# A recurrent block with two layer norms: one product to a slot, x loaded later, a shorter prologue, and a root on a pair

## The chip, the cores and the metric

The kernel runs on one core of a Trainium2 chip. The metric is the device time of one execution in microseconds; a kernel's time is the median of its runs. Engines: TensorE (PE; PEld is its weight load), VectorE (DVE), ScalarE (ACT), GpSimd (POOL) and SyncE (SP), which only issues transfers here.

## The reference

```python
def layernorm(x):                       # over the last axis, eps 1e-5, no gain, no bias
    return (x - mean(x)) / sqrt(var(x) + 1e-5)

# x: (8, 512, 128)   batch, sequence, model
u  = x @ Wi.T + bi
sp = x @ Ws.T + bs
for t in range(512):                    # the recurrence, for 8 sequences at once
    state = tanh(state @ A.T + u[t] @ B.T) + sp[t]
    y[t]  = state @ C.T
x = layernorm(x + y @ Wo.T + bo)
# gated feed-forward, integer weights times 1/127, hidden size 384
x = layernorm(x + (silu(x @ wg.T) * (x @ wu.T)) @ wd.T)
```

## The kernel before

**Folding.** With h = tanh of step t, state = h + sp, so the argument of the next tanh is z = A h + (A Ws) x of the step before + (B Wi) x + a constant. The prologue multiplies the weights (`BWi_T`, `AWs_T`, `WoC_T`, `mix_x_T`) and the biases (`z_col`, spread to `z_wide`, and `out_bias`) on the chip. VectorE copies each product out of PSUM and counts `folded`.

**Blocks and slots.** The 512 steps are cut into 32 blocks (`NBLK`) of `STEPS` = 16 steps; a block has 16 steps x 8 sequences = 128 columns (`BLK`). One step is a slot: `chain_step` waits for the last tanh (`h_ready`) and adds A h (8 columns) to the part of z that already lies in the PSUM bank `pre[parity]`; ScalarE's `chain_tanh` reads it and writes 8 columns of `h`. Between two chain steps TensorE is given other products of 128 columns, written out by hand in `period` (L341 to L369). Every product goes through `mm` (L269 to L275), which splits it into four column groups; in fp32 each group is two matmuls with their loads, so a product is 8 + 8 instructions, all of them on L273.

**What a period does.** While block k is stepped through, its period makes `pre` for block k+1 (`pre_x`, `pre_prev_x`, `pre_bias`), finishes the mix of block k-1 (`mix_h`; its norm is `norm1`), turns that x1 (`turn_x1`), makes `gate` and `up` of block k-1 (3 tiles each) and `residual` and `down` of block k-2, whose norm is `norm2`; `mix_bias` and `mix_x` are the first two parts of the mix of block k. Slots before: 0 mix_h; 1 to 3 pre; 4 residual; 5 to 7 down; 8 turn_x1; 9 mix_bias and mix_x; 10 to 12 gate; 13 to 15 up. ScalarE puts the gate tanhs behind steps 13 to 15. VectorE's order in a period is norm1(k-1), copy_x1T(k-1), norm2(k-2), hidden(k-1). Block 0 has a period of its own (L394 to L426) with the rest of the folding in it; block 1's has no down work (`down_job=False`). Blocks 2 to 31 are a loop of two periods on TensorE (L429); VectorE's loop begins with block 4, ScalarE's with block 2. In places without a product, `keep_warm` multiplies bf16 zeros into `warm_ps`.

**The front.** SP issues the weights, then x in pieces: blocks 0, 1, 2 to 7, and from L168 blocks 8 to 31 (1536 KB), ahead of its loop of stores. TensorE's order ahead of step 0's z is L376 to L389. For block 0 the columns below `HEAD` are made apart in `pre[1]`, with `bi_head` and `bs_head` from GpSimd.

**A norm.** `ln_stats`, `ln_moments`, `ln_half` (nh = -(var + eps)/2), `ln_guess` (a first r by integer arithmetic), three Newton steps of `ln_square` (t = r nh r, L493) and `ln_improve` (r = (t + 1.5) r, L500), and `ln_out`. Each operation waits for the one before on `dve_step`.

**The tail.** After the last tanh: mix_h, a filler, residual and down of block 30, eight fillers, turn_x1 of block 31, gates and ups in six banks of their own, residual and down of block 31 and the last norm2. VectorE interleaves norm1(31) with norm2(30) (L614 to L635).

Of the kernel before, what the change touches and what calls it, by code (L numbers as in the profile page):

```python
# [39 lines left out]
WARM = 384  # L40
COLS = 32
HEAD = 32


def post_ln_recurrent_block(nc, x_t, w_chain, w_out, bo_row, w_gate_up, w_down, out):
# [5 lines left out]
    with ctx:  # L51
# [44 lines left out]
        rs = sb("rs", [BLK, 2, 3])  # L96
# [25 lines left out]
        last_gate = [pre[0], pre[1], gate_ps]  # L122
        last_up = [up_ps, mix_bank[0], mix_bank[1]]
# [30 lines left out]
        def _(sp):  # L154
# [12 lines left out]
            a, b = X_CHUNKS[3]  # L167
            sp.dma_start(x_sb[:, a:b], x_t[:, a:b]).then_inc(x_loaded[3], 16)  # L168
# [62 lines left out]
        def _(act):  # L231
# [35 lines left out]
        def _(pe):  # L267
# [66 lines left out]
            def down(k, j, tile=0):  # L334
# [6 lines left out]
            def period(k, parity, down_job=True):  # L341
                for i in range(STEPS):
                    chain_step(k, i, parity)
                    if not down_job and 4 <= i < 8:
# [4 lines left out]
                    if i == 1:  # L349
                        pre_x(k + 1, 1 - parity)  # L350
                    if i == 2:
                        pre_prev_x(1 - parity)
                    if i == 3:
                        pre_bias(1 - parity)
                    if i == 4 and down_job:
                        residual(k - 2)
                    if 5 <= i < 5 + HT and down_job:
                        down(k - 2, i - 5)
                    if i == 8:
                        turn_x1(k - 1, 1 - parity)  # L360
                    if i == 9:
                        mix_bias(parity)
                        mix_x(parity)
                    if i == 10 and not down_job:
                        pe.wait_ge(weights_ready, 2)
                    if 10 <= i < 10 + HT:
                        gate(k - 1, i - 10)
                    if 13 <= i < 13 + HT:
                        up(i - 13)  # L369
# [302 lines left out]
```

## Time and profile before

| | us |
|---|---|
| median of 3 runs | 302.70 (302.11 to 302.83) |
| the profiled execution | 301.32 |
| its span, first to last instruction | 299.6 |
| PE, PEld, DVE, ACT busy in the span | 266.9, 130.5, 190.5, 108.8 |

The page comes from one profiled execution. Matmuls are pipelined, so a busy PE is not PE at its peak: the record of one matmul reaches into the next. The chain that ended last tells which engine's work set the end. In the timeline "idle before" is what the engine did not do ahead of a row, with what ended it; "issue" means that nothing in the profile explains it. Granted clock is 1.0 for TensorE's full clock.

### The profile page before, as it was taken

Reading aid. Unit: us, or ns where it says so; the run is one execution under the profiler, and the core shown is the slowest. Engines: PE = TensorE matmul, PEld = TensorE weight load, DVE = VectorE, ACT = ScalarE, POOL = GpSimd, SP = SyncE. Lnnn points to the kernel's source line nnn. Section 1 sums busy time; section 2 is a strip of 40 time slices with the busy share of each in tenths; the row PEclk is TensorE's granted clock in tenths of the full one; section 3 lists DMA queues with packets and bytes.
Section 4 is the critical chain, followed back from the end, with each engine's and each line's share of the span. In section 5 each row is a group of like instructions: output and inputs, shape, how many; then the busy total and the mean of one; then the engine's idle time right before and its main releaser. Section 6 shows DMA issues by size and latency. Waiting matters only on the chain.

```text
span 299.6 us, 21055 instructions
## 1 busy us (share of the span) xinstructions
PE 266.9 (89%) x8738; PEld 130.5 (44%) x8738; DVE 190.5 (64%) x814; ACT 108.8 (36%) x610; POOL 11.8 (4%) x44
## 2 busy tenths in 40 slices
PE   8799999999999999999999999999999999999983
PEld 5444444444444444444444444444444444444442
DVE  1234766676676667667666766766676676667675
ACT  2233333333333333333333333333333333333310
POOL 3000000000000000000000000000000000000000
PEclk9979999999999999999999999999999999999999
DMA  4800000000000000000000000000000000000000
GB/s 92 321 8 4 15 11 9 0 9 9 9 9 9 9 0 9 9 9 9 9 9 0 9 9 9 9 9 9 0 9 9 9 9 9 9 0 9 9 12 18
DMA packets 6063, 5.37 MB, mean 18 GB/s; under 512 B 673, under 2 KB 5666, under 8 KB 5922
## 3 DMA queue, kind: packets, MB, share of 16 engines
q1 hardware_dynamic: 5762, 5.05, 5.4%
q8 instruction: 10, 0.16, 0.2%
q10 hardware_dynamic: 288, 0.13, 0.2%
q14 instruction: 3, 0.02, 0.0%
HBM read 3.08 MB, written 2.10 MB: 17 GB/s over the span
## 4 chain that ended last, share of the span: by engine, by line
PE 61%; ACT 26%; issue 10%; DVE 2%; DVEq 0%
ACT h L241 26%; PE pre_odd L273 25%; PE pre_even L273 25%; PE mix_even L273 3%; PE mix_odd L273 3%; PE warm_ps L273 3%; PE down_ps L273 2%; DVE rs L493 0%; PE gate_ps L273 0%; PE up_ps L273 0%; DVE rs L500 0%; DVE stats L470 0%; DVE gt L531 0%; DVE mv L476 0%; DVE rs L481 0%
## 5 line engine op out<-in xcount | busy, mean ns | idle before, releaser
L241 ACT ACTIVATE h<-pre_odd 128x8 f32<-128x8 f32 x259 | 46.1, 178 | 87.7 <-PE pre_odd L273 87.7
L241 ACT ACTIVATE h<-pre_even 128x8 f32<-128x8 f32 x252 | 44.8, 178 | 87.4 <-PE pre_even L273 87.4
L273 PE MATMUL pre_odd<-h,wc 128*32 128x8 f32 x2072 | 64.7, 187 | 12.5
L273 PEld LDWEIGHTS pre_odd<-h,wc 128*32 128x32 f32 x2072 | 41.1, 108 | 79.4 <-ACT h L241 77.6
L273 PE MATMUL pre_even<-h,wc 128*32 128x8 f32 x2016 | 62.9, 186 | 13.3 <-issue 1.8
L273 PEld LDWEIGHTS pre_even<-h,wc 128*32 128x32 f32 x2016 | 39.8, 108 | 77.8 <-ACT h L241 74.3
L493 DVE SCALAR_TENSOR_TENSOR rs<-rs 128x1 f32<-128x1 f32 x192 | 42.1, 219 | 6.8
L531 DVE SCALAR_TENSOR_TENSOR gt<-th,gate_ps 128x384 f32<-128x384 f32 x31 | 17.2, 554 | 34.0 <-ACT th L246 34.0
L273 PE MATMUL down_ps<-wd,hid 128*32 128x128 f32 x768 | 38.2, 274 | 0.5 <-DVE hid L535 0.5
L273 PE MATMUL gate_ps<-x_T,wgu 128*32 128x128 f32 x752 | 38.1, 274 | 0.0
L273 PE MATMUL up_ps<-x_T,wgu 128*32 128x128 f32 x752 | 38.0, 274 | 0.0
L500 DVE SCALAR_TENSOR_TENSOR rs<-rs 128x1 f32<-128x1 f32 x192 | 30.5, 159 | 6.5
L246 ACT ACTIVATE th<-gate_ps 128x128 f32<-128x128 f32 x94 | 25.5, 271 | 0.0
L211 POOL COPY x_blk<-x_sb 128x136 f32 (+1 forms) x32 | 9.7, 302 | 261.1 <-PE mix_even L273 133.7
L535 DVE TENSOR_TENSOR hid<-gt,up_ps 128x384 f32<-128x384 f32 x31 | 17.2, 553 | 1.1
L273 PEld LDWEIGHTS down_ps<-wd,hid 128*32 128x32 f32 x768 | 15.9, 113 | 0.9 <-DVE hid L535 0.8
L273 PEld LDWEIGHTS gate_ps<-x_T,wgu 128*32 128x32 f32 x752 | 15.5, 113 | 0.0
L273 PEld LDWEIGHTS up_ps<-x_T,wgu 128*32 128x32 f32 x752 | 15.5, 113 | 0.0
L476 DVE BATCH_NORM_AGGREGATE mv<-stats 128x2 f32<-128x6 f32 x64 | 11.6, 182 | 6.0
L524 DVE COPY x_T<-mix_even 128x128 f32<-128x128 f32 x16 | 4.7, 291 | 16.5 <-PE mix_even L273 16.5
L273 PE MATMUL warm_ps<-warm 128*32 128x384 bf16 (+3 forms) x176 | 13.7, 382 | 1.3 <-DVE warm L560 1.3
L506 DVE TENSOR_SCALAR y<-down_ps,mv,rs 128x128 f32<-128x128 f32 x32 | 13.1, 410 | 1.5
(100 smaller groups left out, 233.1 us busy)
## 6 DMA issues: line engine op xcount, KB each, us to landing
out<-y SPq DMA_DIRECT2D x32, 64.0 KB, 1.6
x_sb<-x_t SPq DMA_DIRECT2D x1, 1536.0 KB, 10.1
x_sb<-x_t SPq DMA_DIRECT2D x1, 384.0 KB, 4.7
wgu_int<-w_gate_up SPq DMA_DIRECT2D x1, 384.0 KB, 4.6
wd_int<-w_down SPq DMA_DIRECT2D x1, 192.0 KB, 5.4
wc<-w_chain SPq DMA_DIRECT2D x1, 128.0 KB, 2.5
wo<-w_out SPq DMA_DIRECT2D x1, 128.0 KB
wc<-w_chain ACTq DMA_DIRECT2D x1, 65.0 KB, 2.6
```

The lines of the kernel that those rows point to most:

```text
L211: nc.gpsimd.tensor_copy(x_blk[:, parity, :], x_sb[:, bass.ds(k * BLK - BATCH, BATCH + BLK)]).then_inc(x_blk_ready, 1)
L241: nc.scalar.activation(h[:, parity, i * BATCH:(i + 1) * BATCH], z(k, i, parity), TANH).then_inc(h_ready, 1)
L246: nc.scalar.activation(th[:, j, :], gate_ps[:, j * BLK:(j + 1) * BLK], TANH, scale=0.5).then_inc(th_ready, 1)
L273: last = nc.tensor.matmul(out[c:c + COLS, :], lhsT[:, c:c + COLS], rhs, start=start, stop=stop, skip_group_check=True)
L476: return signal(nc.vector.bn_aggr(mv[:, n, :], stats[:, n, :]))
L493: return signal(nc.vector.scalar_tensor_tensor(out=t, in0=r, scalar=nh, in1=r, op0=ALU.mult, op1=ALU.mult))
L500: return signal(nc.vector.scalar_tensor_tensor(out=r, in0=t, scalar=1.5, in1=r, op0=ALU.add, op1=ALU.mult))
L506: nc.vector.tensor_scalar(dst, v, mean, r, ALU.subtract, ALU.mult).then_inc(done, 1)
L524: nc.vector.tensor_copy(x1_T[:], x1T(parity)).then_inc(x1T_copied, 1)
L531: gated = signal(nc.vector.scalar_tensor_tensor(out=gt[:], in0=th[:], scalar=1.0, in1=tiles(gate_ps), op0=ALU.add, op1=ALU.mult))
L535: nc.vector.tensor_tensor(hid[:], gt[:], tiles(up_ps), ALU.mult).then_inc(hid_ready, 1)
```

## The change

- **Period.** mix_h 0, residual 1, down 2 to 4, pre_x 5, turn_x1 6, pre_prev_x 7, gate 0 and gate 1 in slot 8, gate 2 in slot 9, up 10 to 12, pre_bias 13, mix_bias 14, mix_x 15. The gate tanhs stand behind steps 10 to 12. In block 1 the fillers stand in slots 1 to 4, 512 columns each, instead of 384 + 192 in slots 4 to 7.
- **x.** The stores of blocks 0 and 1 are written out ahead of SP's loop and the last two behind it; the 1536 KB of x are issued behind block 1's store.
- **Prologue.** The folding of the biases (two products of one column) and the head's other products no longer stand ahead of step 0's z. HEAD is 40 columns. Block 0 has fillers in slots 3, 8, 10 and 13 only, its products are spread over the other slots.
- **Root.** The pair (r, nh r) is kept side by side: t = (nh r) r is a plain product, and one operation multiplies both by (t + 1.5). There is one operation more per norm.
- **Tail.** Three fillers go; block 31's residual and down write the bank `warm_ps`; VectorE's interleaving is written anew.

```diff
-WARM = 384
+WARM = 512
-HEAD = 32
+HEAD = 40
...
+        last_down = warm_ps
...
-            a, b = X_CHUNKS[3]
-            sp.dma_start(x_sb[:, a:b], x_t[:, a:b]).then_inc(x_loaded[3], 16)
...
-            with nc.sync.Fori(0, NBLK // 2) as j:
+            store(0, 0)
+            store(1, 1)
+
+            a, b = X_CHUNKS[3]
+            sp.dma_start(x_sb[:, a:b], x_t[:, a:b]).then_inc(x_loaded[3], 16)
+            with nc.sync.Fori(1, NBLK // 2 - 1) as j:
                 store(j * 2, 0)
                 store(j * 2 + 1, 1)
+            store(LAST - 1, 0)
+            store(LAST, 1)
...
-                    if ffn and 13 <= i < 13 + HT:
-                        gate_tanh(k - 1, i - 13)
+                    if ffn and 10 <= i < 10 + HT:
+                        gate_tanh(k - 1, i - 10)
...
-            mm(down_ps[:, 0:1], A_T, bs_col, start=True, stop=False)
-            mm(down_ps[:, 0:1], B_T, bi_col, start=False, stop=True).then_inc(products, 1)
-
-            pe.wait_ge(head_ready, 2)
+
+            pe.wait_ge(head_ready, 1)
             mm(z(0, 0, 0), B_T, bi_head[:, 0:BATCH], start=True, stop=False)
-            mm(pre[1][:, BATCH:HEAD], B_T, bi_head[:], start=True, stop=False)
-            mm(pre[1][:, BATCH:HEAD], A_T, bs_head[:], start=False, stop=False)
             pe.wait_ge(folded, 1)
             pe.wait_ge(x_loaded[0], 16)
             mm(z(0, 0, 0), BWi_T, x_sb[:, 0:BATCH], start=False, stop=True).then_inc(z_ready, 1)
-            mm(pre[1][:, BATCH:HEAD], BWi_T, x_sb[:, BATCH:HEAD], start=False, stop=False)
+            mm(pre[1][:, BATCH:HEAD], BWi_T, x_sb[:, BATCH:HEAD], start=True, stop=False)
+            mm(pre[1][:, BATCH:HEAD], B_T, bi_head[:], start=False, stop=False)
+            pe.wait_ge(head_ready, 2)
+            mm(pre[1][:, BATCH:HEAD], A_T, bs_head[:], start=False, stop=False)
...
                 chain_step(0, i, 0)
-                keep_warm(WARM)
-                if i in (8, 11, 14):
-                    keep_warm(192)
+                if i in (3, 8, 10, 13):
+                    keep_warm(WARM)
                 if i == 1:
                     mm(pre[0][:, HEAD:BLK], BWi_T, x_sb[:, HEAD:BLK], start=True, stop=False)
+
+                    mm(down_ps[:, 0:1], A_T, bs_col, start=True, stop=False)
+                    mm(down_ps[:, 0:1], B_T, bi_col, start=False, stop=True).then_inc(products, 1)
...
             mix_h(1)
-            keep_warm(512)
             residual(LAST - 1)
...
-            keep_warm(512)
-            residual(LAST)
+
+            mm(last_down[:, 0:D], x1_T[:], ident[:], start=True, stop=False)
             for j in range(HT):
-                down(LAST, j, tile=j)
+                down(LAST, j, tile=j, down_ps=last_down)
...
+            def ln_first(n, before):
+
+                mean, var, nh, r, t = scratch(n)
+                dve.wait_ge(dve_step, before)
+                signal(nc.vector.scalar_tensor_tensor(out=t, in0=r, scalar=nh, in1=r,
+                                                      op0=ALU.mult, op1=ALU.mult))
+                return signal(nc.vector.tensor_tensor(rs[:, n, 2:3], nh, r, ALU.mult))
+
             def ln_square(n, before):
...
+                return signal(nc.vector.tensor_tensor(t, rs[:, n, 2:3], r, ALU.mult))
+
+            def ln_improve_pair(n, before):
+                mean, var, nh, r, t = scratch(n)
+                dve.wait_ge(dve_step, before)
+                return signal(nc.vector.scalar_tensor_tensor(
+                    out=root_pair(n), in0=t.to_broadcast([BLK, 2]), scalar=1.5, in1=root_pair(n),
+                    op0=ALU.add, op1=ALU.mult))
...
-                at = ln_guess(n, ln_half(n, ln_moments(n, at)))
-                for _ in range(NEWTON):
-                    at = ln_improve(n, ln_square(n, at))
-                return at
+                at = ln_first(n, ln_guess(n, ln_half(n, ln_moments(n, at))))
+                at = ln_improve_pair(n, at)
+                at = ln_improve_pair(n, ln_square(n, at))
+                return ln_improve(n, ln_square(n, at))
...
-            first = ln_improve(0, ln_square(0, first))
-            first = ln_square(0, first)
+            first = ln_improve_pair(0, ln_first(0, first))
             dve.wait_ge(down_ready, LAST)
             w = down_ps[:, 0:D]
-            second = ln_stats(w, 1)
+            other = ln_stats(w, 1)
+            first = ln_square(0, first)
+            other = ln_moments(1, other)
+            first = ln_improve_pair(0, first)
+            other = ln_half(1, other)
+            first = ln_square(0, first)
+            other = ln_guess(1, other)
             first = ln_improve(0, first)
...
+            other = ln_first(1, other)
             ln_out(x1[:, 1, :], v, 0, first, x1_ready)
```

## Rows read from the trace of the kernel before

**Rows 1.** The page, part 4: the chain that ended last, shares of the span
```profile
PE 61%; ACT 26%; issue 10%; DVE 2%; DVEq 0%
```

**Rows 2.** The timeline, TensorE's matmuls: start us, us, engine, operation, out<-in, count
```profile
152.29 0.25 PE L273 MATMUL pre_even<-h,wc 128*32 128x8 f32 x8
152.38 0.41 PE L273 MATMUL mix_even<-out_bias,row 128*32 128x128 f32 x8
152.60 0.40 PE L273 MATMUL mix_even<-mix_x_T,x_blk 128*32 128x128 f32 x8
152.84 0.25 PE L273 MATMUL pre_even<-h,wc 128*32 128x8 f32 x8
...
286.52 0.25 PE L273 MATMUL pre_odd<-h,wc 128*32 128x8 f32 x8
```

**Rows 3.** The timeline, the front of the kernel
```profile
4.35 0.51 PEld L273 LDWEIGHTS down_ps<-wc 128*32 128x32 f32 x16
4.43 0.29 DVE L563 COPY prev_x_T<-gate_ps 128x128 f32<-128x128 f32 x1 [3.23 <-PE gate_ps L273]
...
4.74 0.22 PEld L273 LDWEIGHTS mix_even<-bi_head,wc 128*32 128x32 f32 x8
...
5.06 0.22 PEld L273 LDWEIGHTS mix_even<-x_sb,prev_x_T 128*32 128x32 f32 x8
...
5.68 0.20 PEld L273 LDWEIGHTS pre_odd<-h,wc 128*32 128x32 f32 x8 [0.18 <-ACT h L241]
...
6.29 0.24 PE L273 MATMUL pre_odd<-h,wc 128*32 128x8 f32 x8
```

**Rows 4.** The timeline, TensorE's two waits for issue (idle before in brackets)
```profile
9.07 0.11 PEld L273 LDWEIGHTS pre_odd<-z_wide,ident 128*32 128x32 f32 x1 [0.23 <-issue]
...
15.00 0.21 PE L273 MATMUL pre_even<-h,wc 128*32 128x8 f32 x4 [1.83 <-issue]
```

**Rows 5.** Stretches: us, busy us (and count) by engine, granted clock, DMA share, GB/s
```profile
9.07:15.00 5.93, 4.03 (x131) 2.26 (x128) 1.59 (x5) 1.24 (x7) 0.30 (x1) 1.00 0.79 319
16.08:19.50 3.42, 3.42 (x96) 1.65 (x96) 2.33 (x11) 1.03 (x6) 0.00 (x0) 0.54 0.02 5
```

**Rows 6.** DMA queues, 10 to 13 us: packets, MB, share of 16 engines
```profile
q1 hardware_dynamic: 141, 1.22, 98.0%
```

**Rows 7.** DMA queues, 100 to 280 us, all that is listed
```profile
q1 hardware_dynamic: 3024, 1.38, 2.7%
```

**Rows 8.** The timeline, ScalarE's tanh of the recurrence behind the long wait
```profile
15.30 0.18 ACT L241 ACTIVATE h<-pre_even 128x8 f32<-128x8 f32 x1 [2.38 <-PE pre_even L273]
...
16.98 0.18 ACT L241 ACTIVATE h<-pre_odd 128x8 f32<-128x8 f32 x1 [0.41 <-PE pre_odd L273]
...
19.95 0.18 ACT L241 ACTIVATE h<-pre_odd 128x8 f32<-128x8 f32 x1 [0.42 <-PE pre_odd L273]
```

**Rows 9.** The page, part 5: VectorE's one-element steps, busy us, mean ns | idle before
```profile
L493 DVE SCALAR_TENSOR_TENSOR rs<-rs 128x1 f32<-128x1 f32 x192 | 42.1, 219 | 6.8
...
L500 DVE SCALAR_TENSOR_TENSOR rs<-rs 128x1 f32<-128x1 f32 x192 | 30.5, 159 | 6.5
```

**Rows 10.** The timeline, the last block's work behind the last tanh
```profile
287.07 0.43 PE L273 MATMUL mix_odd<-WoC_T,h 128*32 128x128 f32 x8
...
288.27 0.29 DVE L470 BATCH_NORM_STATS2 stats<-mix_odd 128x6 f32<-128x128 f32 x1
...
290.62 0.41 DVE L506 TENSOR_SCALAR x<-mix_odd,mv,rs 128x128 f32<-128x128 f32 x1
...
291.08 0.16 PEld L273 LDWEIGHTS mix_odd<-ident,x 128*32 128x32 f32 x8 [0.58 <-DVE x L506]
...
291.58 0.29 DVE L524 COPY x_T<-mix_odd 128x128 f32<-128x128 f32 x1
...
292.42 0.28 ACT L246 ACTIVATE th<-pre_even 128x128 f32<-128x128 f32 x1 [5.23 <-PE pre_even L273]
...
292.82 0.28 DVE L540 SCALAR_TENSOR_TENSOR gt<-th,pre_even 128x128 f32<-128x128 f32 x1
```

More of the change, by code:

```diff
@@ L95, in post_ln_recurrent_block @@
         mv = sb("mv", [BLK, 2, 2])
-        rs = sb("rs", [BLK, 2, 3])
+        rs = sb("rs", [BLK, 2, 4])
         pre = [bank("pre_even"), bank("pre_odd")]
@@ L332, in residual, with down @@
                 mm(down_ps[:, 0:D], x1_T[:], ident[:], start=True, stop=False)
-            def down(k, j, tile=0):
+            def down(k, j, tile=0, down_ps=down_ps):
                 pe.wait_ge(hid_ready, k + 1 + tile)
@@ L343, in period @@
                     chain_step(k, i, parity)
-                    if not down_job and 4 <= i < 8:
+                    if not down_job and 1 <= i < 5:
                         keep_warm(WARM)
-                        keep_warm(192)
                     if i == 0:
                         mix_h(1 - parity)
-                    if i == 1:
+                    if i == 1 and down_job:
+                        residual(k - 2)
+                    if 2 <= i < 2 + HT and down_job:
+                        down(k - 2, i - 2)
+                    if i == 5:
                         pre_x(k + 1, 1 - parity)
-                    if i == 2:
+                    if i == 6:
+                        turn_x1(k - 1, 1 - parity)
+                    if i == 7:
                         pre_prev_x(1 - parity)
-                    if i == 3:
-                        pre_bias(1 - parity)
[L355 to L361, printed above, removed]
+                    if i == 8:
+                        if not down_job:
+                            pe.wait_ge(weights_ready, 2)
+                        gate(k - 1, 0)
+                        gate(k - 1, 1)
+                    if i == 9:
+                        gate(k - 1, 2)
+                    if 10 <= i < 10 + HT:
+                        up(i - 10)
+                    if i == 13:
+                        pre_bias(1 - parity)
+                    if i == 14:
                         mix_bias(parity)
+                    if i == 15:
                         mix_x(parity)
[L364 to L369, printed above, removed]
             pe.wait_ge(warm_ready, 1)
@@ L465, in scratch, with root_pair @@
             def scratch(n):
-                return mv[:, n, 0:1], mv[:, n, 1:2], rs[:, n, 0:1], rs[:, n, 1:2], rs[:, n, 2:3]
+                return mv[:, n, 0:1], mv[:, n, 1:2], rs[:, n, 0:1], rs[:, n, 1:2], rs[:, n, 3:4]
+            def root_pair(n):
+                return rs[:, n, 1:3]
             def ln_stats(v, n):
@@ L492, in ln_square @@
                 dve.wait_ge(dve_step, before)
-                return signal(nc.vector.scalar_tensor_tensor(out=t, in0=r, scalar=nh, in1=r,
-                                                             op0=ALU.mult, op1=ALU.mult))
+                return signal(nc.vector.tensor_tensor(t, rs[:, n, 2:3], r, ALU.mult))
[5 more added lines that the diff above has]
+                    op0=ALU.add, op1=ALU.mult))
             def ln_improve(n, before):
@@ L549, in last_hidden, with norm2 @@
                                         ALU.mult).then_inc(hid_ready, 1)
-            def norm2(k, parity, stored=None):
+            def norm2(k, parity, stored=None, down_ps=down_ps):
                 dve.wait_ge(down_ready, k + 1)
@@ L616, in _ @@
             first = ln_guess(0, ln_half(0, ln_moments(0, ln_stats(v, 0))))
[L617 to L618 removed]
+            first = ln_improve_pair(0, ln_first(0, first))
             dve.wait_ge(down_ready, LAST)
             w = down_ps[:, 0:D]
[L621 to L627 removed]
+            other = ln_stats(w, 1)
[5 more added lines that the diff above has]
+            other = ln_guess(1, other)
+            first = ln_improve(0, first)
+            other = ln_first(1, other)
             ln_out(x1[:, 1, :], v, 0, first, x1_ready)
[L629 to L630 removed]
+            other = ln_improve_pair(1, other)
+            other = ln_square(1, other)
+            other = ln_improve_pair(1, other)
             copy_x1T(LAST, 1)
[L632 to L633 removed]
+            other = ln_improve(1, ln_square(1, other))
             dve.wait_ge(y_stored[0], 16 * (NBLK // 2 - 1))
[L635 removed]
+            ln_out(y[:, 0, :], w, 1, other, y_ready)
             gated = [last_gated(0), last_gated(1)]
@@ L640, in _ @@
             last_hidden(2, gated[2])
-            norm2(LAST, 1, NBLK // 2 - 1)
+            norm2(LAST, 1, NBLK // 2 - 1, down_ps=last_down)
 def kernel(L0_attn_x, L0_attn_Wi, L0_attn_bi, L0_attn_Ws, L0_attn_bs, L0_attn_Wo, L0_attn_bo,
```

32 lines of the change are left out of this document (10 added, 22 removed).

## The prediction, made before the changed kernel ran

> **What bounds the kernel now.** I read the page first: the span of 299.6, then the chain that ended last. TensorE and ScalarE hold 87% of that chain and VectorE 2% [rows 1], so the recurrence sets the time: 512 steps, each four column groups of a small product, a tanh, and back. Then the timeline inside one period: two chain products follow each other at 152.29 and 152.84, and between them stand two whole 128-column products, from 152.38 and 152.60 [rows 2]: 0.09 for the chain's eight matmuls, 0.22 for each product. From 152.29 to the chain product at 286.52 lie 246 steps: 134.23 / 246 = 0.5456 us a slot. A slot with two products is as long as the others: product work is hidden in the steady part unless a wait for VectorE holds TensorE up. So the place to look is where slots are longer than 0.546, and what stands before the first and behind the last.
>
> The first tanh hangs on the weight loads at 5.06, the next chain products are at 5.68 and 6.29 [rows 3]. TensorE has two holes put down to issue, 0.23 at 9.07 and 1.83 up to 15.00 [rows 4]. Between them it takes some 130 matmuls and as many weight loads, and from 16.1 it runs at a granted clock of 0.54 [rows 5]. In the same stretch data moves at 98% of the DMA engines' time [rows 6]; from 100 to 280 us the only queue that moved anything is the stores' [rows 7]. So the loop's code is not read again, and I read the holes as straight-line code arriving late behind the 1536 KB load of L168, the large transfer in flight then. ScalarE gives the slots: the tanh at 15.30 follows 2.38 of idle, where a slot of 0.546 less a tanh of 0.18 leaves 0.37; 16.98 to 19.95 is five slots of 0.594 [rows 8].
>
> **The front, one answer.** Ahead of step 0's product the change takes out 32 matmuls for the fold of the biases and 32 for columns 8 to 31 of the first block (16 each for bias and state bias), and moves them behind it. The folding's loads begin at 4.35, those of the biases at 4.74, those of z at 5.06 [rows 3]: 0.39 for the folding and 0.32 / 3 = 0.107 for each small product. What remains ahead is 16 matmuls on `bi_head`, ready early. The next limit is VectorE's copy of BWi_T, 4.43 + 0.29 = 4.72 [rows 3]; a release from VectorE to TensorE costs about 0.06 (x1 is written at 290.62 + 0.41 = 291.03, its load starts at 291.08 [rows 10]). So the load starts at 4.78, not 5.06: gain 0.28. `bs_head` and the wider HEAD (32 columns for 24) lie behind z, in the 0.62 to the second chain product (5.06 to 5.68). After the change z's eight and four more products there, at 0.107, end at 4.78 + 0.54 = 5.32, and the chain goes at 5.40: covered; at twice the price they would cost 0.3, which is in the range.
>
> **Slot 1.** It was 5.68 to 6.29, 0.60. Its 384-column filler goes, but the 32 folding instructions (16 loads, 16 matmuls) come in; pre_even shrinks from 96 to 88 columns. Estimate: chain 0.11, pre_even 88 columns at twice the 0.22 of a 128-column product 0.30 (columns cost double while the clock is at its lower level, which the early loads' slow pace suggests), folding 0.24: 0.65, a loss of 0.05. Bounds: the filler was as long as the folding (gain 0.05), and the folding at its full 0.39 (loss 0.2); 0.24 is nearer the middle since its load interval held the wait for the product ahead as well. The fold's consumer, z_wide, is moved from slot 3 to slot 4, about 7.2 in time; VectorE's two copies need 0.5 from about 6.2. Covered.
>
> **Code and the clock.** The last 1536 KB of x leaves the SP queue ahead of the loop and stands behind store 1, which waits for norm2(1): about 38 us. Without it the other loads (384, 384, 192, 128, 64 KB by the code: 1.15 MB, 2.8 us at the pace of [rows 6] from 5 us on, more with the small packets first) should end between 8 and 10. The change also removes some 110 filler instructions from period 0, so TensorE reaches the next code block later: I count the block it needed at 9.07 as needed in slot 8, about 9.86, and the one it needed at 13.17 in slot 17, about 14.2. A block is about 256 instructions by the count of 131 + 128 in rows 5. Fetched after 9.86 on quiet engines, it should be there by 12.7 to 13.7. So both holes close: about 0.13 for the first (its 0.23 of load idle, less some 0.1 that loads run ahead of matmuls) and 2.38 − 0.37 = 2.01 for the second [rows 4, 8]. The clock of 0.54 (that is the 1.2 GHz level nearly throughout) came after TensorE had idled 1.83 us [rows 4, 5]; without the hole I expect 2.4 GHz: six slots × (0.594 − 0.546) = 0.29. The bounds of this part are 0 (another load hides behind x) and 2.4. I take all of it, since the hole's cause is named by the rows on both sides.
>
> **What x does at 38 us.** The 1.82 us of issue work on SP stands between store 1 and store 2, about 9 us apart: covered. GpSimd needs the data at block 8, about 66 us: covered. Stores share the queue and nobody waits for them soon. A code fetch could meet it; see the rivals.
>
> **The steady part.** The products are permuted, 17 to a period as before, and one slot still has two (gate 0 and 1 in slot 8, 0.09 + 0.22 + 0.22 = 0.53, the pair of rows 2 over again). Every wait must hold, seen from the period's first chain load. mix_h goes out at 0.06, norm1 begins 0.50 later (as the copy at 291.58 behind its product's load at 291.08), so at 0.55, and x1 is written at 0.55 + 2.35 + 0.41 = 3.31 with the durations of [rows 10]; turn_x1 stands in slot 6 at 3.33. That is the tight one: a release at 3.31 + 0.06 = 3.37 is 0.04 late, but a single-product slot has 0.546 − 0.09 − 0.22 = 0.24 to spare. The x1_T copy ends at about 4.1, gates go at 4.4. norm2 runs from 4.0 to 6.7; the gate tanhs move from slots 13 to 15 to slots 10 to 12 and end at 7.2, so hidden runs 7.25 to 8.4, ahead of the next norm1 at 9.27. down waits for it in slot 2 only, residual for norm2 of the period before. GpSimd's copy waits for mix_x, now in slot 15 and not 9, and its reader pre_x stands in slot 5 and not 1. All waits end earlier than needed: 480 slots × 0 = 0.
>
> **The norms' root.** Before: six one-element operations, three of 0.219 (scalar by pointer) and three of 0.159 [rows 9]. After: one of 0.219, one extra multiply, two pair steps, two squares without a pointer and one plain step. Nothing here shows a tensor-tensor on one element; the nearest row is 0.159. The two squares save about 0.06 each, the extra multiply adds an issue interval of 0.09 to 0.14: net about −0.03 to −0.05. Bounds: +0.2 if broadcast and pair each act like the 0.219 form, −0.1. It counts only in the tail (once per norm there).
>
> **The tail.** mix_h's load is at 287.07, norm1(31)'s statistics only at 288.27, without idle before it: VectorE was in hidden(30), which stands ahead in its order [rows 10]. With the gate tanhs three slots earlier (3 × 0.546 = 1.64) that is done at about 286.7, and the statistics start as soon as mix_h is there, 287.07 + 0.50 = 287.57: gain 0.70. The interleaving now puts two operations of the other norm ahead of ln_out and its own extra one: start to ln_out 2.48 for 2.35, loss 0.13. Behind the x1_T copy stand fewer operations, so gated(0), which was at 292.82, starts when tanh 0 is there: 292.42 + 0.28 + 0.04 = 292.74, gain 0.08. The last norm2 gains 0.05. The fillers taken out lay in idle time, the residual goes to another bank without a wait. Tail 0.70 − 0.13 + 0.08 + 0.05 = 0.70.
>
> **Sum.** 0.28 − 0.05 + 0.13 + 2.01 + 0.29 + 0.70 = 3.36. Against the profiled execution, 301.32 (span 299.6 and 1.7 around it): 297.96. The median of the runs is 302.70, 1.38 above; I carry the difference over: 302.70 − 3.36 = 299.3. Were that 1.38 itself stall and slow clock of the first 20 us, it would go as well, giving 297.9: it is an end of the range.
>
> **Rivals.**
> (a) The code stall stays in part: the fetch at about 10 us still meets the end of the weight loads, or its margin of 0.5 is not there. For it: 1.15 MB still stand ahead of it. Against it: from 15 us on, without bulk data, no hole is left. Price about 1: 300.3.
> (b) The fetch meets x at 38 us instead. By my count the block needed at 39.9, near the loop's end, is asked for at 35.7, before x starts. If not: one hole of 2.0 and the slow clock, 2.3: 301.6.
> (c) The removed fillers let the clock fall. For it: slot 12 of period 0 has almost no product and no filler. Against: steady slots hold one product and the clock there is 1.0. Over periods 0 and 1: 31 × 0.048 + 0.4 in the double slot = 1.9: 301.2.
> (d) Slower: norm1 gets too long for slot 6. It decides when the norm grows by more than 0.24 − 0.04 = 0.20; each 0.1 beyond costs 30 × 0.1 = 3.0. With all five changed operations 0.1 longer, 0.5: 0.3 × 30 = 9, so 308.3.
> (e) Slower: the loop is no longer held. Its 1056 instructions (2 periods of 16 steps and 17 products, 16 each) now begin some 140 earlier in the code and may touch one block more, six or seven with the one fetched ahead. If each of 14 returns to its start paid a hole of 1.83 it would be 25.6: 324.9. The trace of before has no code fetch in 180 us of looping [rows 7], so a buffer of at least the five blocks of 256 that the loop lies over is there. The Trainium skill (Runtime: NRT & Kernel Launch, Instruction fetch mechanics) gives TensorE 128 KiB in blocks of 16 KiB, which holds eight, and so no cost; the same section's rule that a branch out of a two-page window forces a fetch would make a stall at every return, and the trace contradicts it.
> (f) It does not do what it says: the tail's 0.70 and the front's 0.28 fail while the stall goes: 300.3.
>
> **How the numbers follow.** Forecast 0.64; (a) 0.10, (b) 0.05, (c) 0.07, (d) 0.05, (e) 0.02, (f) 0.07. The range from 297.8 (the 1.38 gone too) to 300.7 (the rivals at 300.3) holds the forecast, (a) and (f). What a measurement can tell is about 0.3%, 0.9 us. Faster by more: all but (d), (e), and parts of (b) and (c): 0.89. Same 0.04; slower 0.07.
>
> **What would show it.** The first chain load after z at 5.4; no hole of TensorE at about 9 and 13; granted clock 1.0 through 16 to 20 us; period 1 beginning 2.4 us sooner; slots of 0.546 throughout, the turn of x1 without delaying the next step; statistics of the last norm1 0.5 behind mix_h's load; from them to ln_out 2.5. A hole near 40 us, slots of 0.59, a slot 6 above 0.55, or code fetches inside the loop would make it wrong.

## The result, and the profile after

| | before | changed |
|---|---|---|
| median, us | 302.40 (302.08 to 302.83, 4 runs) | 298.31 (297.53 to 299.40, 4 runs) |
| profiled execution, us | 301.32 | 298.30 |
| its span | 299.6 | 296.6 |

The ratio is 0.9866 with a 95% interval of 0.9831 to 0.9901: 4.1 us faster by the medians (3.0 to 5.1 by the interval), 3.02 by the two profiled executions. The forecast was 299.3, from 3.36 saved; the range was 297.8 to 300.7. So the forecast saving lies inside the measured interval, but the saving did not come about as the sum says: one code hole was still there. (A hole here is a stretch in which TensorE stands idle, put down to "issue".)

The page of the changed kernel, its span, the granted clock over 40 slices, and the engines of the chain (answers to [rows 1]):

```profile
span 296.6 us, 20935 instructions
...
PEclk9999999999999999999999999999999999999999
...
PE 60%; ACT 27%; issue 10%; DVE 2%; DVEq 0%
```

The clock is nine tenths or more in each slice; the shares of the chain are within a point of what they were. The recurrence still sets the time.

The front, from the timeline (answers to [rows 3]):

```profile
4.78 0.20 PEld L279 LDWEIGHTS mix_even<-x_sb,prev_x_T 128*32 128x32 f32 x8
...
5.14 0.18 ACT L247 ACTIVATE h<-mix_even 128x8 f32<-128x8 f32 x1 [1.91 <-PE mix_even L279]
...
5.37 0.20 PEld L279 LDWEIGHTS pre_odd<-h,wc 128*32 128x32 f32 x8
...
6.00 0.27 PE L279 MATMUL pre_odd<-h,wc 128*32 128x8 f32 x8
```

z's loads stand at 4.78, as the sum had it, and the first tanh is at 5.14. Before it was at 5.46:

```profile
5.46 0.18 ACT L241 ACTIVATE h<-mix_even 128x8 f32<-128x8 f32 x1 [2.22 <-PE mix_even L273]
```

That is 0.32 earlier. From the first chain loads (5.37) to the next chain product (6.00), the prediction's slot 1, it is 0.63; the sum had 0.65, and before it was 5.68 to 6.29, 0.61.

Then the timeline around 10 us (answers to [rows 4, 8]). It is what the forecast did not have:

```profile
9.66 0.18 ACT L247 ACTIVATE h<-pre_even 128x8 f32<-128x8 f32 x1 [0.37 <-PE pre_even L279]
...
10.37 0.39 PE L279 MATMUL warm_ps<-warm 128*32 128x512 bf16 x1 [0.55 <-issue]
...
10.87 0.18 ACT L247 ACTIVATE h<-pre_even 128x8 f32<-128x8 f32 x1 [1.02 <-PE pre_even L279]
```

The tanh in slot 9 of block 0 comes 1.21 behind the one before it, where a slot is 0.546: 0.66 lost. TensorE had finished its chain step and stood at a filler, waiting for nothing that the profile shows. The hole of 1.83 near 13 us is gone, and with it the slow clock. The stretch from 16 to 20 us (columns as in [rows 5]) has the granted clock at 1.00:

```profile
16.00:20.00 4.00, 3.63 (x124) 1.90 (x128) 1.64 (x9) 1.24 (x7) 0.00 (x0) 1.00 0.00 0
```

The DMA queues of the changed kernel in three stretches, 6 to 7, 7 to 8 and 8 to 9 us, tell why something is left:

```profile
q1 hardware_dynamic: 38, 0.12, 73.1%
...
q1 hardware_dynamic: 94, 0.27, 89.8%
...
q1 hardware_dynamic: 152, 0.37, 96.5%
q8 instruction: 1, 0.02, 6.7%
```

Queue q8, kind "instruction", carries the code; one packet there is one fetch of 0.02 MB. There is none until after 8 us, while the data of queue q1 take 73, 90 and 97% of the engines. In the kernel before, the fetch is there between 6 and 7 us:

```profile
q1 hardware_dynamic: 31, 0.08, 81.7%
q8 instruction: 1, 0.02, 10.4%
```

The share is of 16 engines over 1 us, so one packet at 10.4% took 1.66 us and at 6.7% took 1.07. In finer windows the fetch begins at 6.16 before and at 8.08 here; it was complete about 1.4 us later than before. From 60 to 280 us q1 is all that moves, as in [rows 7]: the loop is not read again.

```profile
q1 hardware_dynamic: 3600, 1.64, 2.5%
```

The steady part, one period from its slot 0 (answers to [rows 2]):

```profile
154.11 0.41 PE L279 MATMUL mix_even<-WoC_T,h 128*32 128x128 f32 x8
...
154.58 0.30 DVE L482 BATCH_NORM_STATS2 stats<-mix_even 128x6 f32<-128x128 f32 x1 [0.91 <-PE mix_even L279]
...
156.87 0.41 DVE L531 TENSOR_SCALAR x<-mix_even,mv,rs 128x128 f32<-128x128 f32 x1
...
157.38 0.40 PE L279 MATMUL mix_even<-ident,x 128*32 128x128 f32 x8
...
157.84 0.25 PE L279 MATMUL pre_odd<-h,wc 128*32 128x8 f32 x8
```

mix_h at 154.11, statistics at 154.58, x1 from 156.87, its turn at 157.38 in slot 6 and the next chain step at 157.84, on time: the tight place holds, with the turn waiting for nobody. From the 65th tanh to the last, the tanhs have a mean distance of 0.5454 us (0.5457 before).

The tail (answers to [rows 10]) and the root's operations in part 5 (answers to [rows 9]; L512 is the plain product, L517 the pair; the one square with a pointer that is left, L505, still takes 219 ns):

```profile
284.91 0.43 PE L279 MATMUL mix_odd<-WoC_T,h 128*32 128x128 f32 x8
...
285.40 0.30 DVE L482 BATCH_NORM_STATS2 stats<-mix_odd 128x6 f32<-128x128 f32 x1 [0.84 <-PE mix_odd L279]
...
287.86 0.41 DVE L531 TENSOR_SCALAR x<-mix_odd,mv,rs 128x128 f32<-128x128 f32 x1
...
289.96 0.29 DVE L565 SCALAR_TENSOR_TENSOR gt<-th,pre_even 128x128 f32<-128x128 f32 x1
...
291.83 0.30 DVE L482 BATCH_NORM_STATS2 stats<-warm_ps 128x6 f32<-128x128 f32 x1 [0.57 <-PE warm_ps L279]
...
294.12 0.41 DVE L531 TENSOR_SCALAR y<-warm_ps,mv,rs 128x128 f32<-128x128 f32 x1
```

```profile
L517 DVE SCALAR_TENSOR_TENSOR rs<-rs 128x2 f32<-128x2 f32 x128 | 20.5, 160 | 4.4
L512 DVE TENSOR_TENSOR rs<-rs 128x1 f32<-128x1 f32 x128 | 20.3, 159 | 4.3
```

The statistics of the last norm1 start 0.49 behind mix_h and not 1.20; from there to x1 it is 2.46; the last norm takes 2.29 from statistics to output and not 2.35. Of before, the last tanh of the recurrence and the last y:

```profile
286.84 0.18 ACT L241 ACTIVATE h<-pre_odd 128x8 f32<-128x8 f32 x1 [0.20 <-PE pre_odd L273]
...
297.00 0.41 DVE L506 TENSOR_SCALAR y<-down_ps,mv,rs 128x128 f32<-128x128 f32 x1
```

From the last tanh to the start of the last y it is 10.16 before; now, from 284.68 to 294.12, 9.44. The pair costs 160 ns and the plain product 159, so both are priced as the nearest row was.

### The profile page after: what moved, and what is told of

Its sections match the earlier page's. It is cut to its first block, busy times and chain, and to the rows that moved or that the text cites. A ratio compares the mean times of both kernels' runs of the same rounds, so it can differ in the third digit from the quotient of the medians.

```text
span 296.6 us, 20935 instructions
## 1 busy us (share of the span) xinstructions
PE 264.5 (89%) x8654; PEld 128.5 (43%) x8654; DVE 190.3 (64%) x878; ACT 108.6 (37%) x610; POOL 11.8 (4%) x44
## 2 busy tenths in 40 slices
DMA packets 6063, 5.37 MB, mean 18 GB/s; under 512 B 673, under 2 KB 5666, under 8 KB 5922
## 4 chain that ended last, share of the span: by engine, by line
PE 60%; ACT 27%; issue 10%; DVE 2%; DVEq 0%
ACT h L247 27%; PE pre_odd L279 26%; PE pre_even L279 25%; PE gate_ps L279 5%; PE down_ps L279 2%; PE warm_ps L279 1%; PE mix_odd L279 0%; DVE stats L482 0%; PE up_ps L279 0%; DVE rs L505 0%; DVE rs L517 0%; DVE mv L488 0%; PE mix_even L279 0%; DVE rs L493 0%; DVE rs L512 0%
## 5 line engine op out<-in xcount | busy, mean ns | idle before, releaser
L279 PE MATMUL down_ps<-wd,hid 128*32 128x128 f32 x744 | 37.3, 274 | 0.0
L279 PE MATMUL gate_ps<-x_T,wgu 128*32 128x128 f32 x752 | 29.8, 274 | 0.0
L517 DVE SCALAR_TENSOR_TENSOR rs<-rs 128x2 f32<-128x2 f32 x128 | 20.5, 160 | 4.4
L512 DVE TENSOR_TENSOR rs<-rs 128x1 f32<-128x1 f32 x128 | 20.3, 159 | 4.3
L279 PEld LDWEIGHTS gate_ps<-x_T,wgu 128*32 128x32 f32 x752 | 17.2, 112 | 0.0
L505 DVE SCALAR_TENSOR_TENSOR rs<-rs 128x1 f32<-128x1 f32 x64 | 14.0, 219 | 2.2
L482 DVE BATCH_NORM_STATS2 stats<-mix_even 128x6 f32<-128x128 f32 x16 | 4.8, 299 | 14.8 <-PE mix_even L279 14.8
L482 DVE BATCH_NORM_STATS2 stats<-mix_odd 128x6 f32<-128x128 f32 x16 | 4.8, 299 | 14.5 <-PE mix_odd L279 14.5
```

What stands on the lines that cost most here:

```text
L279: last = nc.tensor.matmul(out[c:c + COLS, :], lhsT[:, c:c + COLS], rhs, start=start, stop=stop, skip_group_check=True)
L482: return signal(nc.vector.bn_stats(stats[:, n, :], v))
L505: signal(nc.vector.scalar_tensor_tensor(out=t, in0=r, scalar=nh, in1=r, op0=ALU.mult, op1=ALU.mult))
L512: return signal(nc.vector.tensor_tensor(t, rs[:, n, 2:3], r, ALU.mult))
L517: return signal(nc.vector.scalar_tensor_tensor(out=root_pair(n), in0=t.to_broadcast([BLK, 2]), scalar=1.5, in1=root_pair(n), op0=ALU.add, ...
```

## The experiments

Each time below is that of the profiled execution, with the median in brackets where it adds something. A slot is the distance between two tanhs of the recurrence. "The held form" is the changed kernel with one more wait, which the third experiment brings in.

### The load of x alone

```diff
 # kernel before
-            a, b = X_CHUNKS[3]                      # ahead of the loop of stores
-            sp.dma_start(x_sb[:, a:b], x_t[:, a:b]).then_inc(x_loaded[3], 16)
+            store(0, 0)
+            store(1, 1)
+            a, b = X_CHUNKS[3]
+            sp.dma_start(x_sb[:, a:b], x_t[:, a:b]).then_inc(x_loaded[3], 16)
```

> The kernel before with one edit: the last 1536 KB of x are issued behind block 1's store. Theory (code waits behind the load of x): TensorE's hole of 1.83 us at 13 us and the slots of 0.594 behind it go, the small hole at 9 us goes or stays below 0.2; the profiled time falls by 2.1 to 2.5 us from 301.3, to about 299.0. Rival (the hole comes from the code's length or place, whatever moves on the queues): the hole stays near 1.8 us and the time within 0.5 of before.

Measured: 300.23 (median 299.80; ratio 0.9902, 0.9874 to 0.993). The hole at 13 us and the slow slots are gone. But the small one at 9 us has grown. TensorE's matmuls, from the timeline, and the code fetch in the queues from 6 to 7 us:

```profile
10.44 0.30 PE L278 MATMUL pre_odd<-z_wide,ident 128*32 128x128 f32 x1 [1.46 <-issue]
```

```profile
q1 hardware_dynamic: 47, 0.14, 98.1%
q8 instruction: 1, 0.02, 17.7%
```

The slot is 2.19 us. The rival is out, and the theory is half right: the late x closes the hole at the second block of code, but the first block still meets the loads ahead of it (blocks 2 to 7 of x and the feed-forward weights). Its fetch began between 6 and 7 us as before, but took 17.7% of 16 us, 2.8 us, for 1.66 before.

### x early again in the changed kernel

```diff
 # changed kernel
             sp.dma_start(wd_int[:], w_down[:, :]).then_inc(ffn_loaded, 16)
+            a, b = X_CHUNKS[3]
+            sp.dma_start(x_sb[:, a:b], x_t[:, a:b]).then_inc(x_loaded[3], 16)
...
             store(1, 1)
-            a, b = X_CHUNKS[3]
-            sp.dma_start(x_sb[:, a:b], x_t[:, a:b]).then_inc(x_loaded[3], 16)
```

> The changed kernel with the 1536 KB of x issued ahead of the stores again. Theory (the load is what the code waits for): a hole of 1 to 2.5 us comes back between 9 and 15 us, with slots near 0.59 where TensorE idled long; 300.0 to 301.5. Rival (with fewer instructions in the prologue the next block of code is asked for late enough to miss the load): no hole beyond the 0.6 us that is there, 298.3.

Measured: 298.36 (median 299.36). A hole is back at the second block, the one of the large load, from 14.59 to 15.51 with a slot of 1.45, and the one at 10 us is not there in this execution:

```profile
15.51 0.21 PE L279 MATMUL pre_odd<-h,wc 128*32 128x8 f32 x4 [0.73 <-issue]
```

The place is as the theory had it. The size is smaller, 0.9 lost where I had 1 to 2.5, and the time lies below the expected 300.0. It may be that the shorter prologue needs the second block later, when the load is further on, which is the rival in part. One execution can't show it: at the same instruction the kernel before and `period_alone` differ by 0.73 without any change of the prologue. The profiled execution is also the fastest of its four (298.36 to 299.77) and about as fast as the changed kernel's, 298.30; it is the median, 299.36 for 298.31, that puts the early x at about 1 us.

The first block's fetch, of the same prologue as the changed kernel's, began between 6 and 7 us here and took 2.29 us:

```profile
q8 instruction: 1, 0.02, 14.3%
```

### The other loads held back

```diff
 # changed kernel
+            sp.wait_ge(h_ready, 2)
             a, b = X_CHUNKS[2]
             sp.dma_start(x_sb[:, a:b], x_t[:, a:b]).then_inc(x_loaded[2], 16)
             sp.dma_start(wgu_int[:], w_gate_up[:, :]).then_inc(ffn_loaded, 16)
```

> The changed kernel with one wait more: SyncE issues blocks 2 to 7 of x and the feed-forward weights only when the second tanh is done (about 6 us instead of 4.9). Theory (the slot of 1.21 us at 10 us is the same wait: the block of code is fetched from 8.1 us on, behind the 960 KB of these loads): the fetch comes earlier than 8.1 us and the slot falls to 0.55; the time falls by 0.5 to 0.7 us to about 297.7. Rival (that fetch is asked for only when TensorE gets there, loads or not): the slot stays at 1.2 us, the time at 298.3. A price the other way: the feed-forward weights land later, but are needed only from about 12 us on.

Measured: 297.59 (median 297.70, 297.59 to 298.00; ratio 0.9845, 0.9824 to 0.9866). The queues from 6 to 7 us, and the tanhs at 10 us:

```profile
q8 instruction: 1, 0.02, 8.4%
q1 hardware_dynamic: 17, 0.02, 6.7%
```

```profile
10.70 0.18 ACT L248 ACTIVATE h<-pre_even 128x8 f32<-128x8 f32 x1 [0.37 <-PE pre_even L280]
```

The fetch is there before 7 us, with the data at 7%, and no slot before slot 25 is above 0.62. The theory holds, with its number: 0.71 less for a hole of 0.66. TensorE's instructions are the same; only SyncE's are not. With `hold_old_root` below it is the fastest form of this study, and its runs lie within 0.41.

### Both edits of the queue in the kernel before

```diff
 # kernel before, with the edit of "the load of x alone", and
+            sp.wait_ge(h_ready, 2)
             a, b = X_CHUNKS[2]
```

> The kernel before with only its SyncE order edited: the last of x behind block 1's store, and the other bulk loads held until the second tanh. Theory (all code holes of the kernel before come from loads ahead of the fetches): no slot above 0.69 us anywhere, granted clock 1.0 from 16 to 20 us, profiled time 298.8 to 299.1, that is 2.3 to 2.5 below 301.3; what is left to the held form of the changed kernel (297.6) is then the front and the tail, about 1.0 to 1.3. Rival (the prologue's length in code matters too): a hole of 0.5 us or more stays in the first 20 us.

Measured: 298.98 (median 299.39). ScalarE's timeline at the place of the old hole (the tanh ahead of it is at 12.69), and the stretch of the slow clock:

```profile
13.37 0.18 ACT L247 ACTIVATE h<-pre_even 128x8 f32<-128x8 f32 x1 [0.51 <-PE pre_even L279]
...
16.08:19.50 3.42, 3.16 (x112) 1.46 (x104) 1.46 (x6) 1.19 (x7) 0.00 (x0) 1.00 0.02 5
```

2.34 us below the profiled execution of before: the terms 0.13, 2.01 and 0.29 of the sum came to 2.43. One slot of 0.68 is left at the second block (0.13), under the bound of the theory. To the held form of the changed kernel 1.39 remain, where I had 1.0 to 1.3. This form has no large hole in its trace, and yet its four runs lie between 298.97 and 300.30.

### The order of products alone

```diff
 # kernel before, TensorE's period and ScalarE's gate tanhs only
-                    if ffn and 13 <= i < 13 + HT:
-                        gate_tanh(k - 1, i - 13)
+                    if ffn and 10 <= i < 10 + HT:
+                        gate_tanh(k - 1, i - 10)
```

(and `period` as in the change, with fillers of 512 columns in block 1)

> The kernel before with the new order of products in the periods and the gate tanhs behind steps 10 to 12, nothing else. Theory: the slots of the loop stay at 0.546 (the double slot was free), and the gain is one wait in the tail: norm1(31)'s statistics start 0.50 behind mix_h's load and not 1.20 behind, so the stretch from the last tanh to the end is 0.65 to 0.75 shorter; the hole near 13 us stays, and the time is 300.4 to 302.0, as the hole falls. Rival (one product to a slot shortens the slots): the slope of the tanhs falls below 0.5450, each 0.001 worth 0.5 us.

Measured: 301.09 (median 301.34, 10 runs; ratio 0.9975, 0.9959 to 0.9992). The hole near 13 us, and the last norm1:

```profile
15.54 0.21 PE L273 MATMUL pre_even<-h,wc 128*32 128x8 f32 x4 [2.56 <-issue]
...
287.54 0.43 PE L273 MATMUL mix_odd<-WoC_T,h 128*32 128x128 f32 x8
...
288.03 0.30 DVE L473 BATCH_NORM_STATS2 stats<-mix_odd 128x6 f32<-128x128 f32 x1 [0.84 <-PE mix_odd L273]
```

The hole is 2.56 here, for 1.83 in the profiled execution of before at the same instruction: its size is that of one execution. The statistics start 0.49 behind mix_h, as forecast; from the last tanh to the end of the span it is 12.1, for 12.8. From the 65th tanh on the slots' mean is 0.5454, not 0.5457. The rival asked for less than 0.5450, so it is out, but the shorter slots are worth 0.13 us over the kernel.

### A longer norm1

```diff
 # held form
+                root = ln_improve(0, ln_square(0, root))
                 ln_out(x1[:, parity, :], v, 0, root, x1_ready)
```

> The held form of the changed kernel with one Newton step more (a square and an improve, 0.39 us) in each norm1 of VectorE's periods; the result is the same up to rounding. Theory of the prediction (a late turn of x1 has 0.20 us to spare in slot 6, the rest is paid in each period): slot 6 and with it each of 30 periods grows by 0.39 - 0.20 = 0.19, 5.7 us in all, 303.3; if the spare time is 0.27, 3.6 us. Rival (the spare time is larger, up to a whole slot): nothing in the periods, 297.7.

Measured: 302.04 (median 302.20, 302.01 to 302.35, 10 runs), 4.45 above the held form. The slot that ends with the block's tanh 7, the one that holds the turn, is 0.70 or 0.71 in blocks 4 to 31 and 0.63 or 0.64 in blocks 1 to 3; nearly all others stay at 0.545. The turn of x1, the chain step behind it and its tanh:

```profile
159.11 0.43 PE L280 MATMUL mix_even<-ident,x 128*32 128x128 f32 x8 [0.19 <-DVE x L532]
...
159.35 0.22 PE L280 MATMUL pre_odd<-h,wc 128*32 128x8 f32 x8
...
159.69 0.18 ACT L248 ACTIVATE h<-pre_odd 128x8 f32<-128x8 f32 x1 [0.53 <-PE pre_odd L280]
```

The turn now starts at 159.11, the chain step at 159.35 and the tanh at 159.69, which had to wait 0.53 instead of 0.37. In the loop a period pays 0.16 for 0.39: the spare time was 0.23, where the forecast took 0.20. In blocks 1 to 3 it was 0.30; there statistics to x1 took 2.62 us, and 2.68 in the loop. Rival (d) of the prediction was real, it only needs a norm 0.23 us longer; in the changed kernel norm1 is not longer than before (statistics to x1 2.29 us).

### No fillers in the first two blocks

```diff
 # held form
-                if i in (3, 8, 10, 13):
-                    keep_warm(WARM)
...
-                    if not down_job and 1 <= i < 5:
-                        keep_warm(WARM)
```

The fillers multiply zeros into a bank that nothing reads; the output is the same.

> The held form of the changed kernel without the fillers of periods 0 and 1 (slots 3, 8, 10, 13 and 1 to 4). The fillers feed no output. Theory A (one product in most slots keeps the clock): granted clock 1.0 throughout, time within 0.2 of 297.7. Theory B (the fillers hold the clock): clock near 0.5 in a stretch of the first 25 us, slots of 0.594 there and about 0.9 in slot 8 of block 1, 0.3 to 2 us more.

Measured: 298.41 (median 298.40). Three stretches, and the tanh behind block 1's double slot:

```profile
10.00:15.00 5.00, 3.63 (x114) 1.68 (x106) 2.47 (x9) 1.65 (x10) 0.30 (x1) 1.00 0.17 64
15.20:21.90 6.70, 6.11 (x168) 3.82 (x168) 1.90 (x10) 2.34 (x14) 0.00 (x0) 0.50 0.02 5
22.00:26.00 4.00, 3.65 (x129) 1.70 (x121) 2.67 (x14) 1.26 (x8) 0.30 (x1) 1.00 0.00 0
...
19.47 0.18 ACT L248 ACTIVATE h<-pre_odd 128x8 f32<-128x8 f32 x1 [0.79 <-PE pre_odd L280]
```

The granted clock is 1.00, then 0.50 from 15.2 to 21.9 us, then 1.00. In the slow stretch the slots are 0.59, and slot 8 of block 1, with its two products, is 0.96. In all 0.82 us: theory B. So the fillers that are left pay, and rival (c) was one step away. In 10 to 15 us, before the clock fell, TensorE was busy for 3.6 of 5 us.

### The old root, without a hole

```diff
 # held form
-                at = ln_first(n, ln_guess(n, ln_half(n, ln_moments(n, at))))
-                at = ln_improve_pair(n, at)
-                at = ln_improve_pair(n, ln_square(n, at))
-                return ln_improve(n, ln_square(n, at))
+                at = ln_guess(n, ln_half(n, ln_moments(n, at)))
+                for _ in range(NEWTON):
+                    at = ln_improve(n, ln_square(n, at))
+                return at
```

(with the old interleaving in the tail). First without the hold, on the changed kernel itself:

> The changed kernel with the norms' root as before: three squares with the scalar by pointer, no pair, and VectorE's interleaving in the tail as before. Theory (the root counts only in the tail): the steady slots stay at 0.5454; statistics to ln_out goes from 2.29 to 2.35 in the last norm, and in the interleaved one from 2.46 to 2.35; end within 0.15 us of the changed kernel. Rival (the pair shortens norm1 in each period and slot 6 lives on it): slot 6 grows in each period, by up to 0.05 x 30 = 1.5 us.

Measured: 299.59 (median 298.82, 298.03 to 299.59). Of no use for the root: a slot of 2.53 us at the first block of code, and behind it a granted clock of 0.50 for 3.4 us from 10.9 on, with four slots of 0.59 to 0.60, cover it. It is the same prologue as the changed kernel's, whose profiled execution lost 0.66 there. Hence again with the hold:

> The held form of the changed kernel with the old root and the old interleaving in the tail: the comparison without a code hole. Theory: the last norm's statistics to ln_out is 2.35 instead of 2.29, the interleaved one 2.35 instead of 2.46, so both nearly cancel: profiled time within 0.1 of the held form's 297.6, slots 0.5454. Rival (the pair is worth what the prediction's best bound said): 0.1 to 0.3 us slower without it.

Measured: 297.55 (median 297.61, 297.55 to 297.67), against 297.59 of the held form. VectorE's x1 and last y, here and in the held form:

```profile
286.90 0.41 DVE L533 TENSOR_SCALAR x<-mix_odd,mv,rs 128x128 f32<-128x128 f32 x1
...
293.27 0.41 DVE L533 TENSOR_SCALAR y<-warm_ps,mv,rs 128x128 f32<-128x128 f32 x1
```

```profile
287.15 0.41 DVE L532 TENSOR_SCALAR x<-mix_odd,mv,rs 128x128 f32<-128x128 f32 x1
...
293.41 0.41 DVE L532 TENSOR_SCALAR y<-warm_ps,mv,rs 128x128 f32<-128x128 f32 x1
```

The last tanhs are at 283.82 and 283.97, so the last y starts 9.45 and 9.44 behind them. The pair wins 0.05 in the last norm and loses 0.11 in the interleaved one, of which the earlier gated tile gives some back. The new root is worth nothing that can be measured.

### The prologue alone

```diff
 # kernel before with both queue edits
-HEAD = 32
+HEAD = 40
```

(and TensorE's prologue as in the change)

> x_late_hold with the changed kernel's whole prologue (front, HEAD 40, four fillers in block 0) but the old order in the periods, the old root and the old tail. Theory: the first tanh 0.28 to 0.32 earlier (5.14 for 5.46), slots 1 to 3 at 0.59 to 0.61, nothing else; 298.6 to 298.8 for 298.98. Rival (the earlier fillers held the clock or hid a fetch): a slot above 0.65 or slots of 0.594 in the first 25 us, and the gain is gone.

Measured: 298.31 (median 298.41), 0.67 below x_late_hold's 298.98 where 0.2 to 0.4 was expected. The second tanh (the first is at 5.14):

```profile
5.68 0.18 ACT L247 ACTIVATE h<-pre_odd 128x8 f32<-128x8 f32 x1 [0.37 <-PE pre_odd L279]
```

The first tanh is at 5.14 for 5.46, and the slot behind it is 0.54, where the expectation had 0.59 to 0.61: from 5.37 on the chain's eight loads take 0.16. In the changed kernel's trace they take 0.20 to 0.22 until 6.57 and 0.16 only from 7.17 on; 0.20 is also what they take where the granted clock is 0.50 (before, 17 to 18 us). That looks like the lower clock level, left earlier here, but the granted clock reads 1.00 in both traces from 4.3 to 7.5 us, so it is not shown. The last tanh is 0.66 earlier (283.97 for 284.63): 0.32 of front, 0.14 in slots 1 and 2 (x_late_hold had 0.59 and 0.64 for two slots of 0.545), 0.13 the remaining code slot of 0.68, and 0.07 in small differences further on. So what the first slots cost differs between executions, at the same instructions.

### The changed kernel once more

Unedited.

> The changed kernel, unedited, once more. Theory (its remaining hole depends on how the code fetch falls among the loads, so it differs between executions): runs spread over 1 us or more, 297.5 to 299.5, and the profiled hole at block 0's slot 9 need not be the 0.66 us seen before; the held form spread over 0.4. Rival (the hole is fixed by the code): 298.3 each time, hole of 0.66.

Measured: 298.58 (median 298.57, 298.02 to 298.60; ratio 0.9869, 0.9853 to 0.9886). The hole at the same instruction is larger:

```profile
10.64 0.39 PE L279 MATMUL warm_ps<-warm 128*32 128x512 bf16 x1 [0.93 <-issue]
```

Idle is 0.93 where it was 0.55, the slot 1.58 for 1.21. These four runs lie within 0.6 and not over 1; with the first four they span 297.5 to 299.4. The rival's fixed hole is out.

## Why the prediction was right, and where not

**Front: right.** z's loads at 4.78; 0.28 forecast, 0.32 measured at the first tanh. Slot 1: 0.63 to chain, 0.65 forecast. The tanhs' second and third slots were at 0.61 and 0.60 (from the fourth on: 0.545) and lost 0.10 against before, where they had 0.56 and 0.54; the sum had 0.05 of it. As said above, the loads there ran at the pace that they have at a granted clock of 0.50, but no row names the clock as the reason.

**Code and the clock: this step failed.** "Both holes close" was taken whole. The cause was right, code queued behind loads: taking the loads away closes them (x_late_hold: 2.34 of 2.43, clock 1.0), and putting x back makes one (after_x_early). What failed is the reading that only the 1536 KB do it, and that the first block of code, seen to arrive by 9.1 us before, would arrive then again. Its fetch stands among the 960 KB of the other loads; it began after 8 us and not in the stretch from 6 to 7, and 0.66 us were lost. So the sum's 0.13 for this hole came out as a loss of 0.53 against before. That is rival (a) with its price somewhat smaller, 0.66 for 1, and at the first block and not at the second. The hold removed it.

The fetch and the hole go together in all traces without the hold. At the first block the fetch began at 6.16 and took 1.66 us before, 6.28 and 2.8 in `x_late_alone`, 8.08 and 1.1 in the changed kernel, 8.00 and 1.22 in `after_again`, 8.92 and 0.96 in `after_old_root`; each time TensorE went on 1.2 to 1.4 us behind the fetch's end. Where the fetch ended by 8.5 us (`period_alone`, `after_x_early`) there is no hole. At the second block the three traces with a hole have the same 1.3 to 1.4 us between the fetch's end and the next matmul. So a hole comes from a late start or from a slow fetch. What decides which it is stays open: the three late starts are all of the shorter prologue, but `after_x_early` has that prologue too and its fetch began at 6.16.

**The balance of the profiled executions.** From the first tanh to the last: 281.38 before, 279.54 after, 1.84 less. That is 2.43 for the old holes and the slow clock, less 0.66 for the new hole, less 0.10 for slots 1 to 3, and 0.17 for slightly shorter slots (0.5457 less 0.5454 over the last 447 slots gives 0.16): 1.84. With 0.32 ahead and 0.84 behind the last tanh: 3.00 of span, 3.02 of time. Forecast 3.36.

**Why the medians say 4.1.** The forecast carried the 1.38 between the profiled execution and the median of before over to the changed kernel. That was wrong: the changed kernel's profiled execution and its median are 0.01 apart. The forecast lay 1.0 above the measured median: the saving was 0.34 too large, which pulls the time down, and the carried difference 1.37 too large, which pushes it up. The likely reason is that the profiled execution of before had smaller holes than most, but only one execution of before has a trace. For it: at the same instruction `period_alone` had 2.56 for 1.83, 19 runs of before on one chip went from 300.2 to 303.2, and three forms without holes have profiled times within 0.11 of their medians (297.59 and 297.70, 297.55 and 297.61, 298.31 and 298.41). Against it as the whole reason: `x_late_hold`, whose holes are gone but for 0.13, still has its median 0.41 above its profiled time. By medians the two queue edits are worth 2.7 (302.13 to 299.39), for 2.34 by the profiled executions, and the shorter prologue 1.0 (299.39 to 298.41, on two chips), for 0.67. The end of the range, "the 1.38 itself stall", 297.9, came closer to 298.31 than the middle did.

**Steady part: right to 0.2.** No wait is late, and the double slot costs next to nothing (0.58 in block 1, 0.55 in the loop): the products' order alone gives 0.13 us where the forecast had 0, and the whole change 0.17. The spare time in slot 6 was 0.23 for 0.20.

**Tail: right.** 0.70 forecast, 0.72 to the last y (another 0.12 between the last y's start and the span's end was not in it). Its parts: statistics 0.70 forecast, 0.71 measured; interleaving −0.13 and −0.11; the last norm 0.05 and 0.06. gated(0) at 289.96 was 2.10 behind x1's start, for 2.20 before: 0.10 for 0.08.

**Rivals.** (a) in part, above. (b) no: no slot is above 0.56 while x lands behind store 1 (7.0 us, from 39 us on). (c) not in this form, but hold_no_filler shows it at 0.82. (d) no, with its threshold nearly confirmed, 0.23 for 0.20. (e) no. (f) no.

## What to carry over

- Where an engine waits for "issue", look at the instruction queue in the DMA view of just those microseconds. The next block of code is fetched through the same engines as the data, and bulk loads issued ahead of it can delay it. Holding 960 KB for one microsecond gave 0.7 us, and the runs of the changed kernel then lay within 0.41 where they had lain within 1.87 and 0.58.
- Check not only the hole that is seen but each fetch against the loads ahead of it. Here the first block's fetch was a small matter in the one trace of before, and cost up to 2 us in others.
- A single profiled execution gives the size of a random wait only for itself. Where spread is in the runs, a forecast from it should be made for the form without the wait, and the wait added with its own range.

## What the runs showed of the hardware

- A fetch of one block took 0.95 to 2.8 us in these traces, and TensorE went on 1.2 to 1.4 us behind its end where it had to wait.
- The wait for code at one and the same instruction took 1.83 and 2.56 us (before and period_alone), and 0.55 and 0.93 at another (two executions of the changed kernel).
- The Trainium skill (Runtime: NRT & Kernel Launch, Instruction fetch mechanics) has the cost of crossing a 16 KiB block of code as mostly hidden. The trace agrees from 16 us on, where none of the fetches makes a slot above 0.6 in the held form, and disagrees under bulk loads: with data at 98% of the DMA engines from 10 to 13 us before, TensorE stood idle for 1.83 us.
- VectorE's scalar_tensor_tensor on two elements with a broadcast operand takes 160 ns, the tensor_tensor on one 159; only the form with the scalar by pointer takes 219.
- With fillers gone, TensorE's clock went from 1.00 to 0.50 for 6.7 us although most slots still held a product (TensorE busy for 3.6 of the 5 us from 10 to 15 us).
